# Graph attention over 3,327 nodes: eight factored key tiles a batch instead of six, in another order

### What is the reference?

```python
def reference(x, adj, Wq, Wk, Wv, Wo):            # x (3327, 128), adj (3327, 3327), Wq.. (1024, 128)
    h = maximum(layernorm(x), 0)
    n, d, heads = 3327, 128, 8
    q = (h @ Wq.T).reshape(d, n, heads)           # k and v alike
    a = einsum('dnh,dmh->dnm', q, k) * d ** -0.5  # 128 score matrices of 3327 x 3327
    a = softmax(a + adj + adj, axis=2)
    out = einsum('dnm,dmh->dnh', a, v).reshape(n, heads * d)
    return x + out @ Wo.T
```

### What does the change do?

The key tiles of a batch are eight factored and eighteen direct ones, in a written-out order. The eighteen direct tiles are exponentiated in groups of 3, 3, 3, 3, 2 and 4; the places of the factored exponentials and of the factored weighings among the direct ones are lists, and so is the PSUM slot of each tile. Tile 16 to 23 of the keys are the factored ones, and bias, keys and values are read through a map. Direct tiles turn through a ring of 9 buffers instead of 11, factored ones through 4 instead of 3; scores run 10 tiles ahead of the weighing instead of 9. The exponential of the factored bias is taken in the copy from PSUM (two groups of four tiles a row block), and the separate pass over the natural rows goes, with the semaphore on which TensorE waited for it.

```diff
@@ -32,8 +32,7 @@
 SLOTS = 3
 START = 1
 VROW = (NPAD + 1) * VC
-RING = 3
-XD, XG = 11, 3
+XD, XG = 9, 4
 ARENA = max(240 * P, (NT + XD + XG) * W)
 GROUPS = [(4 * k, min(4, NT - 4 * k)) for k in range((NT + 3) // 4)]
 SEGS = [(a, min(BANK, W - a)) for a in range(0, W, BANK)]
@@ -412,31 +411,52 @@
             nc.vector.tensor_tensor(piece_c, shift_rest[:, :], piece_b, ALU.subtract).then_inc(shift_piece, 1)
+APART_AT = 16
+FAST_KINDS = "dddggdddgdddgdddgdddgddgdg"
+FAST_SLOTS = "10120120120120120120120120"
+FAST_GROUPS = (3, 3, 3, 3, 2, 4)
+FAST_EXP_AFTER = (0, 0, 1, 2, 3, 4, 5, 5)
+FAST_WEIGH_AFTER = (1, 2, 6, 9, 10, 12, 14, 16)
 class Path:
-    def __init__(self, name, factored):
+    def __init__(self, name, kinds, slots, sizes, exp_after, weigh_after, ring, ahead, take_at):
         self.name = name
-        self.factored = factored
-        self.kind = ["g" if factored and t % 4 == 3 else "d" for t in range(NT)]
-        self.skip = NT - 1
-        assert (NT + 1) % SLOTS == 0
-        self.nd, self.ng = self.kind.count("d"), self.kind.count("g")
-        self.order = sorted(range(NT), key=lambda t: t + (2 if self.kind[t] == "g" else 0))
-        self.group, self.ring = (3, RING) if factored else (2, 2)
-        direct = [t for t in range(NT) if self.kind[t] == "d"]
-        self.full = self.nd // self.group
-        self.ahead = 9 if factored else 4
-        self.take_at = 9 if factored else 7
-        assert 2 * self.full % self.ring == 0
-        self.groups = [tuple(direct[n:n + self.group]) for n in range(0, self.nd, self.group)]
-        self.exps = sorted(self.groups + [(t,) for t in range(NT) if self.kind[t] == "g"],
-                           key=lambda unit: unit[-1] - (1.5 if self.kind[unit[0]] == "g" else 0))
+        self.kind = list(kinds)
+        self.factored = "g" in self.kind
+        self.slots = [int(c) for c in slots]
+        assert len(self.kind) == len(self.slots) == NT
+        self.direct = [t for t in range(NT) if self.kind[t] == "d"]
+        self.apart = [t for t in range(NT) if self.kind[t] == "g"]
+        self.nd, self.ng = len(self.direct), len(self.apart)
+        self.apart_groups = range(APART_AT // 4, (APART_AT + self.ng) // 4)
+        assert self.ng % 4 == 0
+        apart_tiles = list(range(APART_AT, APART_AT + self.ng))
+        direct_tiles = [n for n in range(NT) if n not in apart_tiles]
+        self.tile = [direct_tiles[self.direct.index(t)] if t in self.direct else apart_tiles[self.apart.index(t)]
+                     for t in range(NT)]
+        self.ahead, self.take_at = ahead, take_at
+        self.ring = {"d": ring, "g": XG}
+        assert 2 * self.nd % ring == 0 and 2 * self.ng % XG == 0 and sum(sizes) == self.nd
+        starts = [sum(sizes[:u]) for u in range(len(sizes))]
+        self.groups = [tuple(self.direct[a:a + n]) for a, n in zip(starts, sizes)]
+        for b in range(2):
+            for group in self.groups:
+                assert self.buffer(b, group[-1]) == self.buffer(b, group[0]) + len(group) - 1
+        self.exps = []
+        for u in range(len(self.groups) + 1):
+            self.exps += [(t,) for t, after in zip(self.apart, exp_after) if after == u]
+            self.exps += self.groups[u:u + 1]
+        self.order = []
+        for n in range(self.nd + 1):
+            self.order += [t for t, after in zip(self.apart, weigh_after) if after == n]
+            self.order += self.direct[n:n + 1]
+        assert sorted(self.order) == list(range(NT))
         self.ne = len(self.exps)
     def exped_with(self, t):
@@ -445,19 +465,13 @@
     def buffer(self, b, t):
-        if self.kind[t] == "g":
-            n, full = self.before(t, "g"), self.ng // RING * RING
-            return (b * full + n) % RING if n < full else RING
-        u = [t in group for group in self.groups].index(True)
-        place = self.groups[u].index(t)
-        return place + self.group * ((b * self.full + u) % self.ring if u < self.full else self.ring)
+        same = self.direct if self.kind[t] == "d" else self.apart
+        return (b * len(same) + same.index(t)) % self.ring[self.kind[t]]
     def weighed_since(self, b, t):
-        same = [u for u in range(NT) if self.kind[u] == self.kind[t]]
+        same = self.direct if self.kind[t] == "d" else self.apart
         for u in reversed([u for u in same if u < t]):
             if self.buffer(b, u) == self.buffer(b, t):
                 return self.order.index(u) + 1
@@ -467,7 +481,7 @@
     def slot(self, t):
-        return (t + (1 if t >= self.skip else 0)) % SLOTS
+        return self.slots[t]
     def slot_holder(self, t):
@@ -483,7 +497,8 @@
 def attend(nc, sem, adj, qk_d, shift_d, v_d, o_d, bias, nat, keys, queries, values, xd, xg, attended, ident, small,
            flag, scores, banks, flatp, acc):
-    fast, general = Path("fast", True), Path("general", False)
+    fast = Path("fast", FAST_KINDS, FAST_SLOTS, FAST_GROUPS, FAST_EXP_AFTER, FAST_WEIGH_AFTER, XD, 10, 17)
+    general = Path("general", "d" * NT, ("012" * NT)[0:NT - 1] + "2", (2,) * (NT // 2), (), (), 4, 4, 7)
     args = (adj, qk_d, shift_d, v_d, o_d, bias, nat, keys, queries, values, xd, xg, attended, ident, small, scores,
             banks, flatp, acc)
     programs = [attention_programs(nc, sem, path, *args) for path in (fast, general)]
@@ -533,7 +548,7 @@
     nd, ng, ne = path.nd, path.ng, path.ne
     nat_loaded = [sem(f"{name}_nat_loaded{b}") for b in range(4)]
-    row_max, nat_ready, nat_exp = sem(f"{name}_row_max"), sem(f"{name}_nat_ready"), sem(f"{name}_nat_exp")
+    row_max, nat_ready = sem(f"{name}_row_max"), sem(f"{name}_nat_ready")
     turned, copied = sem(f"{name}_turned"), sem(f"{name}_copied")
     qk_loaded = [sem(f"{name}_qk_loaded{b}") for b in range(2)]
     v_loaded = [sem(f"{name}_v_loaded{b}") for b in range(2)]
@@ -547,7 +562,6 @@
     CREDIT = NT + START
     HALF = D // 2
-    gview = lambda rows, b: nat[b][0:rows, 0:24 * P].rearrange("p (a q c) -> p a q c", q=4, c=P)[:, :, 3, :]
     rows_of = [P] * (RT - 1) + [RLAST]
     loads_of = [len(range(b, RT, 4)) for b in range(4)]
     NG = len(GROUPS)
@@ -646,8 +660,6 @@
             for j in range(RT):
                 turned_rows = max(rows_of[j], 96)
                 tile = part * RT + j
-                if path.factored:
-                    pe.wait_ge(nat_exp, tile + 1)
                 pe.wait_ge(nat_ready, tile + 1)
                 for k, (t0, n) in enumerate(GROUPS):
@@ -669,16 +681,15 @@
                     pe.wait_ge(qk_loaded[b], (part * HALF + pair + 1) * (16 * BATCH_DMAS))
                 holder, batches = path.slot_holder(t)
-                batches = before - batches
-                if not (first and t < SLOTS):
+                if not (first and batches):
                     if path.kind[holder] == "d":
-                        pe.wait_ge(biased, batches * nd + path.before(holder, "d") + 1 + START)
+                        pe.wait_ge(biased, (before - batches) * nd + path.before(holder, "d") + 1 + START)
                     else:
-                        pe.wait_ge(exped, batches * ne + path.exped_with(holder))
+                        pe.wait_ge(exped, (before - batches) * ne + path.exped_with(holder))
                 for a, w in SEGS:
                     for c in range(CH):
                         last = nc.tensor.matmul(scores[QR * c:QR * (c + 1), path.slot(t), a:a + w],
-                                                keys[b][:, t * P + QR * c:t * P + QR * (c + 1)],
+                                                keys[b][:, path.tile[t] * P + QR * c:path.tile[t] * P + QR * (c + 1)],
                                                 queries[b][:, a:a + w], start=True, stop=True,
                                                 tile_position=(0, QR * c))
                 last.then_inc(scored, 1)
@@ -698,7 +709,7 @@
                     e = xg[:, path.buffer(b, t), :]
                 for c in range(CH):
                     w = CHS[c + 1] - CHS[c]
-                    last = nc.tensor.matmul(acc[32 * c:32 * c + VC, b, 0:w], values[b][:, t * VC:(t + 1) * VC],
+                    last = nc.tensor.matmul(acc[32 * c:32 * c + VC, b, 0:w], values[b][:, path.tile[t] * VC:(path.tile[t] + 1) * VC],
                                             e[:, CHS[c]:CHS[c + 1]], start=(k == 0), stop=(k == NT - 1),
                                             tile_position=(0, 32 * c))
                 last.then_inc(weighed, 1)
@@ -745,14 +756,14 @@
             def batch(pair, b, previous):
                 before = part * D + pair * 2 + b
-                direct = [t for t in range(NT) if path.kind[t] == "d"]
-                for n, t in enumerate(direct):
+                for n, t in enumerate(path.direct):
                     if n == path.take_at and previous is not None:
                         take(*previous)
                     dve.wait_ge(scored, before * NT + t + 1 + CREDIT)
```

(14 more changed lines are left out.)

### What does the profiler show before the change?

The page is one execution under the profiler, slowest core; times in us unless marked ns, Lnnn a source line. Parts: engine busy times, 40 slices in busy tenths (PEclk is TensorE's granted clock), DMA queues, the critical chain, the costliest instruction groups (busy, mean ns, idle before and its releaser), DMA issues. The chain is left out here.

```text
span 10618.3 us, 531157 instructions
## 1 busy us (share of the span) xinstructions
PE 10153.8 (96%) x215026; PEld 5337.7 (50%) x215026; DVE 10292.6 (97%) x11098; ACT 10130.7 (95%) x7127; POOL 6211.8 (59%) x3135
## 2 busy tenths in 40 slices
PE   6699999999899999999989999999998999999998
PEld 3355555555455555555545555555544555555555
DVE  8799999999999999999989999999998999999997
ACT  5699999999899999999989999999998999999996
POOL 4366666666456666666646666666654666666663
PEclk9799999999999999999999999999999999999999
DMA  8311111111211111111121111111111111111113
GB/s 265 104 40 39 38 39 40 39 38 39 76 35 39 38 40 40 38 38 40 40 71 39 38 40 40 39 38 40 40 55 55 38 40 40 38 38 40 40 38 92
DMA packets 326849, 531.76 MB, mean 50 GB/s; under 512 B 40035, under 2 KB 282218, under 8 KB 319978
## 3 DMA queue, kind: packets, MB, share of 16 engines
q1 hardware_dynamic: 326762, 530.47, 15.0%
HBM read 437.44 MB, written 92.87 MB: 50 GB/s over the span
## 5 line engine op out<-in xcount | busy, mean ns | idle before, releaser
L755 DVE TENSOR_TENSOR arena<-scores,arena 128x832 f32<-128x832 f32 x10240 | 9725.5, 1017 | 103.4 <-PE scores L680 38.8
L832 POOL TENSOR_TENSOR arena<-arena 128x832 f32<-128x832 f32 x3072 | 6094.0, 1984 | 4132.6 <-ACT arena L812 4132.6
L806 ACT ACTIVATE arena<-arena 128x2496 f32<-128x2496 f32 (+1 forms) x3584 | 7770.2, 2183 | 63.0 <-DVE arena L755 42.8
L680 PE MATMUL scores<-queries,keys 75*32 75x512 bf16 (+1 forms) x106496 | 7042.6, 340 | 124.4 <-ACT arena L812 79.8
L701 PE MATMUL acc<-arena,values 128*9 128x208 f32 x106496 | 7007.4, 339 | 3.4 <-ACT arena L806 2.3
L680 PEld LDWEIGHTS scores<-queries,keys 75*32 75x32 bf16 x106496 | 2436.2, 95 | 2844.6 <-DVE arena L755 1250.9
L701 PEld LDWEIGHTS acc<-arena,values 128*9 128x9 f32 x106496 | 2632.3, 90 | 2009.0 <-ACT arena L806 266.6
L812 ACT ACTIVATE arena<-scores 128x832 f32<-128x832 f32 x3072 | 2615.7, 851 | 22.6 <-PE scores L680 21.9
L657 PE MATMUL scores<-ident,nat 128*128 128x128 f32 x384 | 64.2, 342 | 182.5 <-ACT nat L790 97.0
L744 DVE COPY attended_sb<-acc 105x208 f32<-105x208 f32 x512 | 187.0, 365 | 13.8 <-PE acc L701 13.8
L234 POOL TENSOR_TENSOR arena<-nat,arena 128x1024 bf16<-128x1024 f32 x52 | 110.8, 2131 | 144.0 <-ACT arena L316 144.0
(11 more groups left out here) (79 smaller groups left out, 757.6 us busy)
## 6 DMA issues: line engine op xcount, KB each, us to landing
keys<-qk_pieces SPq DMA_DIRECT2D x1536, 156.0 KB
queries<-qk_pieces SPq DMA_DIRECT2D x1536, 39.0 KB
values<-values SPq DMA_DIRECT2D x512, 117.0 KB, 4.9
qk_pieces<-arena SPq DMA_DIRECT2D x13, 3072.0 KB, 14.9
attended<-attended_sb SPq DMA_DIRECT2D x2048, 7.3 KB
values<-arena SPq DMA_DIRECT2D x26, 1152.0 KB, 7.1
nat<-in_adj SPq DMA_DIRECT2D x16, 1663.5 KB, 17.6
arena<-attended SPq DMA_DIRECT2D x26, 576.0 KB, 4.2
```

What stands on the lines that cost most here:

```text
L680: last = nc.tensor.matmul(scores[QR * c:QR * (c + 1), path.slot(t), a:a + w], keys[b][:, t * P + QR * c:t * P + QR * (c + 1)], queries[b][ ...
L755: nc.vector.tensor_tensor(xd[:, path.buffer(b, t), :], scores[:, path.slot(t), 0:W], bias[:, t, :], ALU.add).then_inc(biased, 1)
L806: nc.scalar.activation(e, e, ACT.Exp).then_inc(exped, 1)
L832: nc.gpsimd.tensor_tensor(e[:, :], e[:, :], bias[:, t, :], ALU.mult).then_inc(factored, 1)
```

### What were the times without the change?

| | |
|---|---|
| median of 3 runs | 10620.28 us (10618.99 to 10620.83) |
| profiled execution | 10620.12 us, span 10618.3 us |
| busy over the span | VectorE 10292.6 us (97%), TensorE 10153.8 (96%), ScalarE 10130.7 (95%), GpSimd 6211.8 (59%) |
| bias added, line 755 | 10,240 instructions, 9725.5 us busy |
| direct exponentials, line 806 | 3,584 instructions, 7770.2 us busy |
| factored exponentials, line 812 | 3,072 instructions, 2615.7 us busy |
| factored products, line 832 | 3,072 instructions, 6094.0 us busy, 1984 ns each |
| bias exponentials, line 790, full tiles of the first two buffers | 16 instructions, 844 ns each, 134.8 us idle before them, after line 735 |
| bias copies of six banks, line 774 | 168 instructions over 28 row blocks, 79.0 us busy |
| 700 to 2600 us (inside one part) | in 1,900 us: VectorE 1887.67 busy, ScalarE 1887.76, TensorE 1876.84, GpSimd 1170.48, TensorE's granted clock 1.00 |

### What happened to the run time?

Run time went down by 1.2%.

The changed kernel takes 10488.43 us (median of 4 runs, 10488.28 to 10491.36) against 10619.64 us for the kernel before on the same chip (10617.49 to 10620.83). The ratio is 0.9878, with an interval of 0.9865 to 0.989: faster by 131 us. The profiled execution has a span of 10486.6 us.

What follows compares the result with a forecast made beforehand. VectorE, at 19.36 us a batch, was taken to bound the kernel, with ScalarE next at 19.0. From 10620 us, 105 came off for batches and 20 for part starts, put down as 10,490 us, range 10,430 to 10,600.

Steps and rivals of the forecast that it cites:

- VectorE's load held the batch: Inside a part: VectorE's twenty adds and one copy, 19.36 us a batch without a gap, set the pace; the change leaves about 17.4.
- ScalarE would be the next limit, at 19.0 us: Inside a part: ScalarE keeps its 26 tiles, 19.0 us a batch, so at most 0.35 us a batch comes back, 180 us in all.
- The size of the gain in the batches: Batches inside the parts: 19.1 to 19.2 us each after the change, a gain of 100 to 110 us.
- ScalarE's uneven order: Inside a batch: adjacent factored tiles and the group of four make ScalarE's service uneven, so not all of 0.35 us comes back.
- the 19.36 us from which the prediction reckoned: VectorE's twenty adds and one result copy, 2079.27 - 2059.91 from one batch to the next; 512 batches make about 9,900 us.
- its addends for ScalarE: ScalarE's changed batch: eight factored at 0.74, four threes at 2.19, one two at 1.46, one four at 2.91; 19.0 us claimed.
- The rival way: Inside a part: TensorE waits for slots over ScalarE's uneven order, batch 19.6 us, kernel about 10,720 us; chance of slower 0.12.
- the term for the part starts: Four part starts: without the separate bias exponential, one block's copies (some 3 us) and two exponentials saved each, 20 us in all.

### Why was the prediction right, and where two of its terms were wrong?

The measured cause: VectorE's twenty adds and one copy, 19.3 us without a gap, set the length of a batch, and the change took two adds away. ScalarE, whose work stayed the same, became the limit, at 19.06 us. 512 batches times 0.253 us are 129.5 of the 131 us.

- That VectorE's load held the batch was right, and shown by itself: with the old order and six factored tiles, and only the adds cut to 746 of 832 columns, the batch fell to 19.04 us and the kernel to 10480.8 us, a little more than the whole change gave; ScalarE was then busy without a gap. Groups, slots and a lead of ten tiles were not needed for it.
- That ScalarE would be the next limit, at 19.0 us, was right: it is busy for 1,899.94 of 1,900 us inside a part, and with its factored exponentials halved the batch fell below 19.06 us, to 18.9 (one run), and ScalarE began to wait. Other group sizes could change ScalarE's sum little: 832 columns more in an instruction take 2.87 - 2.18 = 0.69 us from start to start, and a tile by itself 0.74 to 0.75. The Trainium skill, "ScalarE: Activation LUTs", section "What ACT_TABLE_LOAD costs", gives one element a cycle in each partition, 0.833 ns, for every function; the trace agrees, with 0.69 us over 832 columns, 0.83 ns.
- The size of the gain in the batches was too small. The prediction held back 0.1 to 0.2 us a batch for ScalarE's uneven order (two factored tiles side by side, a group of four) and so came to 100 to 110 us; ScalarE waited for nothing, and 129.5 us came. Two readings were a little off besides: the 19.36 us from which the prediction reckoned is one of two alternating batch lengths, 19.27 and 19.36, with a mean of 19.31, and its addends for ScalarE make 19.05 us and not 19.0. With these, and nothing held back, the gain is 0.26 us a batch, close to the 0.25 measured. The rival way, in which TensorE would wait for slots until a batch took 19.6 us, did not happen at this load of VectorE. It is no empty fear: with VectorE's load put back to 19.1 us in the new order by wider adds, which also hold their slots longer, the batch was 20.11 us, while the old order with 19.3 us ran at 19.31. The new order leaves VectorE idle where factored tiles stand close together, 1.6 us a batch in the changed kernel, and that is free only as long as VectorE has the time to lose.
- The size of the term for the part starts was wrong. At a part start VectorE prepares seven row blocks of the bias one after the other, and ScalarE copies each into place. The prediction expected 20 us from dropping the separate pass of bias exponentials, since one block's copies would no longer wait for the next block's exponential. The part edges and the start together gave 1.3 us. The pass itself was worth more: with it alone put back, for eight tiles instead of six, the kernel took 10500.9 us, 12.5 more.
- What the prediction left out of that term is, first, who sets the pace when ScalarE has less to do. Only what lies behind the last row block counts, since ahead of it these waits lie under VectorE's 5.5 us a row block and some 19 us of waiting for the fifth block's load. Behind it ScalarE was busy for 5.88 us before and 2.57 after (at one part start). But the way from the last row block to the first scores got shorter only from 6.05 us to 5.10, 4.61, 4.20 and 3.10 at the four part starts, 7.2 us in all, since ScalarE now waits for TensorE's transposes of that block. With the pass put back it was 6.26 us each time; that is 8.0 of the 12.5 us, and where the rest lies is not shown.
- Second, it left out what the new order takes back at the edges. From the first scores to the first exponential it takes 3.8 us at three part starts and 2.8 at one, instead of 3.1 at three and 2.4 at one, 2.4 us more in all. The slots of a batch now begin 1, 0, 1, so that the third tile's scores wait for the first's add (TensorE starts two tiles at 2897.97 and goes on at 2900.07, after a wait for VectorE), where the old order gave the first three tiles three free slots. And from the end of the last exponential to the last copy of a part it takes 2.17 instead of 1.47 us, 2.8 in all. By these distances 7.2 - 2.4 - 2.8 = 2.0 us are left, near the 1.3 measured.

So the total of 10,490 us against 10,488 owes its closeness to two errors that cancel, 25 us too little in the batches and 19 us too much at the part starts; the sum as it was written, 10620 - 105 - 20, makes 10,495 and was put down as 10,490. That closeness is luck. The mechanism and the next limit were right; the two sizes were not.

### What carries over to other kernels?

Where three engines are each above 95% busy, add up each one's work per iteration from start to start: the difference between the largest sum and the second is what lightening the first can bring, and here all of it came. At a part start, work taken off one engine counted only where it lay behind the last load and the last row block, and there only until the next engine, TensorE with its transposes, set the pace. And an order that leaves an engine idle in places was paid for here as soon as that engine had the old load again: 20.11 us a batch for 19.1 us of work.

### What did the runs show of the hardware that was not expected?

Two adds a batch on VectorE with both inputs in SBUF, set into its idle gaps, made the changed kernel 22% slower (12825.91 us, one run). VectorE, then GpSimd, at one of them:

```profile
1041.44 2.52 DVE L769 TENSOR_TENSOR spare<-arena 128x832 f32<-128x832 f32 x1
1043.89 3.12 DVE L765 TENSOR_TENSOR arena<-scores,arena 128x832 f32<-128x832 f32 x3
1046.92 1.01 DVE L769 TENSOR_TENSOR spare<-arena 128x832 f32<-128x832 f32 x1
```

```profile
1041.11 4.66 POOL L844 TENSOR_TENSOR arena<-arena 128x832 f32<-128x832 f32 x2 [0.25 <-ACT arena L824]
1048.30 3.88 POOL L844 TENSOR_TENSOR arena<-arena 128x832 f32<-128x832 f32 x2 [2.52 <-ACT arena L824]
```

Beside GpSimd's products the add took 2.52 us, and the two products 4.66 instead of 3.88; at 1046.92, with GpSimd idle, the same add took 1.01. VectorE's other adds, with one input in PSUM, stayed at 1.02 us with GpSimd at work. The Trainium skill, "SBUF — State Buffer", section "Who interferes with whom", says that a VectorE instruction with two SBUF inputs contends with a GpSimd instruction that reads SBUF, and one with at most one SBUF input, outside the two-port performance modes, does not. The trace agrees on both.

VectorE's adds of scores came late by that, TensorE waited for their slots, and its granted clock fell from 1.00 to 0.50 (2.4 to 1.2 GHz). It fell in the third of these stretches of 3 us, after a stretch in which TensorE was busy for 2.04 us (columns as in the table by stretches above):

```profile
1038.00:1041.00 3.00, 3.00 (x76) 1.70 (x72) 3.00 (x5) 3.00 (x4) 1.98 (x1) 1.00 0.21 80
1041.00:1044.00 3.00, 2.04 (x44) 0.78 (x36) 3.00 (x3) 2.86 (x3) 2.89 (x2) 1.00 0.04 10
1044.00:1047.00 3.00, 2.05 (x24) 0.91 (x28) 2.85 (x4) 0.91 (x1) 1.78 (x1) 0.61 0.00 0
1047.00:1050.00 3.00, 3.00 (x40) 1.39 (x36) 0.93 (x2) 2.12 (x3) 1.70 (x1) 0.50 0.00 0
```

At 0.50 TensorE started 40 matmuls in 3 us, at 1.00 76, and was busy for all of both stretches. Over the whole run the granted clock is 0.86 in the mean, against 0.99 in the changed kernel. So the stall of VectorE was paid for twice, by the stall and by slower matmuls behind it; how much each cost, this run doesn't separate.
